# Expert tiles of two 128-row parts, each part with its own expert, and experts read into registers a tile ahead

## The chip, the cores and the metric

The kernel runs on one core of a Trainium2 chip. The metric is the device time of one launch in microseconds. Three runs of the kernel before took 1931.44, 1932.01 and 1937.31 us; the median is 1932.01.

## The reference

The program is a small stack over 8 sequences of 512 rows of 256 numbers, in float32: a cross attention with 16 heads, a transformer block with a mixture of experts, another cross attention and a gated feed-forward layer. The change lies in the mixture of experts alone. There are 8 experts and every row is sent to the 2 with the highest gate:

```python
probs = softmax(xf @ w_gate)                 # xf: 4096 rows of 256
top_w, top_i = top_k(probs, 2)
top_w = top_w / top_w.sum(-1)
for e in range(8):
    gate_e = sum(where(top_i == e, top_w, 0))
    he = gelu(xf @ w1[e] + b1[e])            # 256 -> 1024
    out = out + gate_e[:, None] * (he @ w2[e] + b2[e])   # 1024 -> 256
```

So 8192 pairs of a row and an expert go through two matrix products, 256 to 1024 and 1024 to 256.

## The kernel before, in words

The program is a row of phases; a barrier parts them. `phase_experts` is the sixth of seven. The phase ahead of it has sorted the rows by expert: each expert has a region of the scratch tensor `xs`, and each row's place (`slots`) is known; the last of the scattered writes are still issued by GpSimd at the start of `phase_experts` (L1646).

*Tiles.* The rows of an expert are cut into tiles of `TE` = 256 rows, the last one filled up with zero rows. How many rows an expert has is known only on the chip, so the program always runs the greatest number of tiles that can arise: 8192 / 256 + 7 = 39. VectorE works out, on the chip, which expert each tile has (`emap`) and at which row it begins (`in_row`), L1655 to L1676.

*Precision.* All weights of the experts lie in SBUF (`ew_to`) as a high and a low half in f16, and so do the activations. A product is the sum of three: high by high, high by low, low by high (`PRODUCTS`).

*One tile on TensorE.* The rows of a tile are transposed (`transpose`, L1772). `hidden(f)` (L1782), for f = 0 to 3, makes two chunks of 128 of the 1024 hidden units for all 256 rows: for each chunk, 3 products by 2 halves of the depth = 6 matmuls with a weight block as the stationary operand and 256 columns of x moving. `output(f)` (L1797) takes the same two chunks back to 256 numbers: for each 128-row half `t`, 2 chunks by 3 products = 6 matmuls with hidden activations stationary and a weight block of 256 columns moving. ScalarE applies gelu between them (L1760, 256 columns at a time) and VectorE splits the result into its halves (L1718, L1719), so `output` follows `hidden` by two groups:

```python
for f in range(FP):                          # body(s, q), L1818
    hidden(s, q, e, f)
    if f < 2: output(s - 1, 1 - q, before, f + 2)
    else:     output(s, q, e, f - 2)
    if f == 1: transpose(s + 1, 1 - q)
```

*Registers.* The tiles run in a loop on each engine (`tiles`, L1574): two tiles ahead of the loop, two to each turn, the odd one behind it. So the expert of a tile is a number in a register. `expert_of` (L1816) reads it from `emap` with `value_load`, which also checks that it is in range; each body reads the expert of its tile and that of the tile before. Every weight address, `ew_to[:, ds(e, 1), ...]`, is then an expression of that register. [...]

*Order and waits.* The order on each engine is written out by hand. `hidden` waits until the bank's former contents are read (`h_free`), `output` until the split halves are there (`hl_ready`), the first `output` of a tile also until VectorE has taken the former tile's result from the two output banks (`y_free`, `out_tile`, L1698). SP asks for x, the two biases and the stores (`load`, `store`, L1604 to L1624).

Of the kernel before, what the change touches and what calls it, by code (L numbers as in the profile page):

```python
# [6 lines left out]
F32 = mybir.dt.float32  # L7
# [24 lines left out]
TE = 256  # L32
# [3 lines left out]
TILES = CHOSEN * B * S // TE + E_N - 1  # L36
# [1496 lines left out]
def phase_experts(nc, c, scr, ew_to, ew_in, slots, hist, ones, xs_out, ys_tile, rows):  # L1533
# [3 lines left out]
    xf = [moving.take([P, DC, TE]) for p in range(2)]  # L1537
    hf = moving.take([P, FC, TE])
    hl = [c.sb(f"hl{p}", [P, 2, FC, TE], F16) for p in range(2)]
    xT = [c.sb(f"xT{p}", [P, 2, DC, TE], F16) for p in range(2)]  # L1540
    yo = [c.sb(f"yo{p}", [P, 2, D]) for p in range(2)]
    b2 = [c.sb(f"b2_{p}", [P, D]) for p in range(2)]
    b1 = [c.sb(f"b1_{p}", [P, FC]) for p in range(2)]
    NM = B * S // TE
    grid_i, grid = c.sb("grid_i", [P, NM], I32), c.sb("grid", [P, NM])
    tile_i, tile_f = c.sb("tile_i", [P, TILES], I32), c.sb("tile_f", [P, TILES])
# [3 lines left out]
    cmp = c.sb("cmp", [P, E_N, NM])  # L1550
    early = Arena(hl[1][:].rearrange("p r f t -> p (r f t)"))
    beyond, cmp2, cmp3 = (early.take(shape) for shape in ([P, CHOSEN * NT, E_N - 1], [P, TILES, E_N], [P, TILES, E_N]))
    ends = [c.sb(f"ends{k}", [P, E_N]) for k in range(2)]
    emap_f, emap = c.sb("emap_f", [P, TILES]), c.sb("emap", [P, TILES], I32)
    row_f, in_row, slot_f = c.sb("row_f", [P, TILES]), c.sb("in_row", [P, TILES], I32), c.sb("slot_f", [P, CHOSEN * NT])
    moved = c.sb("moved", [P, CHOSEN * NT])
    lng, lnb = c.sb("lng", [P, DC]), c.sb("lnb", [P, DC])
    ident = c.sb("ident", [P, P])
    zero = hl[0][:].rearrange("p r f t -> p (r f t)")[:, 0:4 * D].bitcast(F32)

    psX = [c.ps(f"psX{p}", [P, DC * TE]) for p in range(2)]
    psH = [c.ps(f"psH{k}", [P, 2, TE]) for k in range(4)]
# [11 lines left out]
    def tiles(eng, body):  # L1574

        for s in range(2):
            body(s, s)
        with eng.Fori(1, TILES // 2) as i:
            for q in range(2):
                body(i * 2 + q, q)  # L1580
        if TILES % 2:
            body(TILES - 1, 0)

    def zero_rows(eng, at):
        eng.dma_start(scr["xs"][ds(at, TE)].rearrange("(p h) d -> p (h d)", h=2), zero).then_inc(zero_out, 16)

    with nc.Block() as block:

        @block.sync
        def _(sp):  # L1590
# [13 lines left out]
            def load(s, q):  # L1604
                e = sp.value_load(emap[0:1, ds(s, 1)], min_val=0, max_val=E_N - 1)
                at = sp.value_load(in_row[0:1, ds(s, 1)], min_val=0, max_val=E_N * REGION * TE)
                if not (isinstance(s, int) and s < 2):
                    sp.wait_ge(x_ps, s - 1)
                    sp.wait_ge(h_free, (s - 1) * FC + 8)
                sp.dma_start(b1[q][:], scr["b1"][ds(e, 1)].rearrange("o p f -> p (o f)")).then_inc(xt_in[q], 16)  # L1610
                sp.dma_start(xt[q][:], scr["xs"][ds(at, TE)].rearrange("(h p) c -> p h c", p=P)
                             ).then_inc(xt_in[q], 16)
                return e

            def store(s, q):
                sp.wait_ge(y_free, s + 2)
                sp.dma_start(scr["ys"][ds(s * TE, TE)].rearrange("(h p) d -> p h d", p=P), yo[q][:]
                             ).then_inc(y_out[q], 16)

            def body(s, q):  # L1620
                e = load(s, q)
                if not (isinstance(s, int) and s < 2):
                    store(s - 2, q)
                sp.dma_start(b2[q][:], scr["b2"][ds(e, 1)].to_broadcast([P, D])).then_inc(b2_in[q], 16)  # L1624
# [8 lines left out]
        def _(pool):  # L1633
            pool.iota(grid_i[:], pattern=[[TE, NM]], base=0, channel_multiplier=0).then_inc(set_done, 1)
            pool.iota(tile_i[:], pattern=[[1, TILES]], base=0, channel_multiplier=0).then_inc(set_done, 1)
# [6 lines left out]
            pool.tensor_copy(grid[:], grid_i[:]).then_inc(set_done, 1)  # L1642
            pool.tensor_copy(tile_f[:], tile_i[:]).then_inc(set_done, 1)
# [7 lines left out]
        def _(dve):  # L1651
# [6 lines left out]
            link(dve.tensor_tensor(cmp[:], count[:].unsqueeze(2).to_broadcast([P, E_N, NM]),  # L1658
                                   grid[:].unsqueeze(1).to_broadcast([P, E_N, NM]), ALU.is_gt))
            link(dve.tensor_reduce(ntile[:], cmp[:], axis=AX.X, op=ALU.add))  # L1660
# [3 lines left out]
            while step < E_N:  # L1664
# [3 lines left out]
            link(dve.tensor_tensor(cmp2[:], tile_f[:].unsqueeze(2).to_broadcast([P, TILES, E_N]),  # L1668
                                   ends[z][:].unsqueeze(1).to_broadcast([P, TILES, E_N]), ALU.is_ge))
            dve.tensor_reduce(emap_f[:], cmp2[:], axis=AX.X, op=ALU.add)  # L1670
            link(dve.tensor_tensor(cmp3[:], cmp2[:], more[:].unsqueeze(1).to_broadcast([P, TILES, E_N]), ALU.mult))
            dve.tensor_scalar(emap[:], emap_f[:], float(E_N - 1), None, ALU.min).then_inc(map_ready, 1)
            link(dve.tensor_reduce(row_f[:], cmp3[:], axis=AX.X, op=ALU.add))
            link(dve.tensor_tensor(row_f[:], row_f[:], tile_f[:], ALU.add))
            link(dve.tensor_scalar(row_f[:], row_f[:], float(E_N * REGION), float(TE), ALU.min, ALU.mult))
            dve.tensor_copy(in_row[:], row_f[:]).then_inc(map_ready, 1)  # L1676
# [5 lines left out]
            link(dve.tensor_reduce(moved[:], beyond, axis=AX.X, op=ALU.add))  # L1682
            link(dve.scalar_tensor_tensor(out=slot_f[:], in0=moved[:], scalar=-float(TE), in1=slot_f[:], op0=ALU.mult,
# [14 lines left out]
            def out_tile(s, q):  # L1698
# [4 lines left out]
                dve.wait_ge(b2_in[q], (s - q) * 8 + 16)  # L1703
                for h in range(2):
                    dve.scalar_tensor_tensor(out=yo[q][:, h, :], in0=psY[h][:, 0:D], scalar=1.0 / WSCALE, in1=b2[q][:],
# [26 lines left out]
        def _(act):  # L1732
# [7 lines left out]
            def transposed(s, q):  # L1740
# [5 lines left out]
                for d in range(DC):  # L1746
                    last = act.activation(xf[q][:, d, :], psX[q][:, d * TE:(d + 1) * TE], ACT.Identity,  # L1747
# [20 lines left out]
        def _(pe):  # L1768
# [3 lines left out]
            def transpose(s, q):  # L1772
                pe.wait_ge(xt_in[q], (s - q) * 16 + 32)
                if not (isinstance(s, int) and s < 2):
                    pe.wait_ge(xf_ready, s - 1)
                for ch in range(DC):
                    for h in range(2):
                        last = pe.transpose(psX[q][:, ch * TE + h * P:ch * TE + (h + 1) * P],  # L1778
# [3 lines left out]
            def hidden(s, q, e, f):  # L1782
# [12 lines left out]
                last.then_inc(h_ps, 1)  # L1795

            def output(s, q, e, f):  # L1797
# [4 lines left out]
                for t in range(2):  # L1802
# [12 lines left out]
            def expert_of(s):  # L1815
                return pe.value_load(emap[0:1, ds(s, 1)], min_val=0, max_val=E_N - 1)  # L1816
# [784 lines left out]
```

## Time and profile before

The profiled execution took 1929.81 us; its span, first to last instruction, is 1928.0 us. The stage of the expert tiles lies between 1084 and 1525 us of it.

| engine | busy us | share of the span | instructions |
|---|---|---|---|
| TensorE, matmuls (PE) | 1691.6 | 88% | 13793 |
| TensorE, weight loads (PEld) | 1036.5 | 54% | 13794 |
| VectorE (DVE) | 1259.7 | 65% | 2258 |
| ScalarE (ACT) | 1079.0 | 56% | 2084 |
| GpSimd (POOL) | 579.1 | 30% | 487 |

Busy times run beside one another. Matmuls are pipelined, so a matmul's row shows longer than the time that it takes from the next one: a busy PE can still be waiting for instructions. The work of a sequencer (registers, branches, waits) is in none of these numbers; the answers for a single line list it, under PEldq for TensorE. Idle time whose end no other engine explains is put down to "issue".

### The profile page before, as it was taken

How to read it: one execution, taken by the hardware profiler on the slowest of the kernel's cores; microseconds unless marked ns; L12 is line 12 of the kernel's file. 1: busy time of each engine (PE TensorE's matmuls, PEld its weight loads, DVE VectorE, ACT ScalarE, POOL GpSimd, SP SyncE). 2: the span in 40 equal slices, each digit the busy share in tenths (PEclk: the TensorE clock that was granted, in tenths of full speed). 3: DMA queues.
4: the chain of work that ended last, by engine and by line, in shares of the span. 5: the costliest groups of instructions: out<-in, count | busy, mean ns of one | idle time of the engine just before them, and what ended most of it. 6: DMA issues, size and time to landing. Idle time of an engine off the chain costs nothing. (4 is left out here: it accounts for less than half of the span.)

```text
span 1928.0 us, 40032 instructions
## 1 busy us (share of the span) xinstructions
PE 1691.6 (88%) x13793; PEld 1036.5 (54%) x13794; DVE 1259.7 (65%) x2258; ACT 1079.0 (56%) x2084; POOL 579.1 (30%) x487
## 2 busy tenths in 40 slices
PE   7979888999899799999775599999999659999997
PEld 4642222222376344444464488888888535556555
DVE  6768878899376577778387255555555357666763
ACT  5527777888645277777552244444444235555552
POOL 5634699860052033333357200000000233222000
PEclk9988989999999699999886799999999869999999
DMA  6742666540134222110434212222221332222000
GB/s 222 242 146 71 208 207 207 187 129 21 47 105 123 67 58 81 50 48 27 199 124 164 85 55 61 57 60 55 63 60 55 118 132 70 86 77 65 33 12 22
DMA packets 111012, 188.08 MB, mean 98 GB/s; under 512 B 17041, under 2 KB 83617, under 8 KB 107041
## 3 DMA queue, kind: packets, MB, share of 16 engines
q1 hardware_dynamic: 104160, 168.52, 27.1%
q0 software_dynamic: 6144, 16.79, 2.6%
q8 instruction: 80, 1.31, 0.3%
q10 hardware_dynamic: 576, 1.05, 0.1%
q14 instruction: 52, 0.42, 0.1%
HBM read 112.12 MB, written 69.74 MB: 94 GB/s over the span
## 5 line engine op out<-in xcount | busy, mean ns | idle before, releaser
L1173 DVE TENSOR_REDUCE a_nm<-a_psS 128x2 f32<-128x1024 f32 (+1 forms) x384 | 434.4, 1175 | 57.4 <-PE a_psS L1023 46.1
L1153 ACT ACTIVATE a_prob<-a_psE 128x512 f32<-128x512 f32 (+2 forms) x660 | 337.1, 562 | 102.1 <-PE a_psE L1045 98.4
L1045 PE MATMUL a_psE<-wall 50*128 50x512 f16 (+3 forms) x1024 | 284.3, 352 | 28.3 <-DMA wall<-a_nrow 16.7
L1023 PE MATMUL a_psS<-wall 49*128 49x512 f16 (+4 forms) x1024 | 268.8, 364 | 30.1 <-DVE a_nm L1173 13.4
L1760 ACT ACTIVATE rows<-ex_psH,ex_b 128x256 f32<-128x256 f32 x312 | 130.8, 470 | 214.9 <-PE ex_psH L1791 214.9
L1791 PE MATMUL ex_psH<-ex_xT,wall 128*128 128x256 f16 x1872 | 232.1, 274 | 6.1 <-DVE ex_xT L1696 3.4
L1805 PE MATMUL ex_psY<-wall,ex_hl 128*128 x1872 | 229.8, 273 | 0.9 <-DVEq L1707 0.4
L1045 PEld LDWEIGHTS a_psE<-wall 50*128 50x128 f16 x1024 | 75.0, 95 | 265.2 <-ACT a_prob L1153 110.8
L2003 POOL DMA_INDIRECT la_yg<-s_ys,slots x64 | 64.0, 1000 | 474.2 <-POOLq L2512 455.7
L1791 PEld LDWEIGHTS ex_psH<-ex_xT,wall 128*128 x1872 | 182.6, 98 | 32.8 <-issue 11.1
L1805 PEld LDWEIGHTS ex_psY<-wall,ex_hl 128*128 128x128 f16 x1872 | 179.9, 98 | 31.4 <-issue 11.0
L1718 DVE CAST ex_hl<-rows 128x512 f16<-128x512 f32 x156 | 66.7, 427 | 180.6 <-ACT rows L1760 178.9
L1061 PE MATMUL a_psO<-a_prob,wall 128*32 128x512 f32 (+3 forms) x1576 | 168.3, 514 | 2.3 <-ACT a_prob L1153 0.7
L1153 ACT ACTIVATE wall<-a_psE 128x512 f32<-128x512 f32 x236 | 130.1, 603 | 28.6 <-PE a_psE L1045 26.9
L915 POOL TENSOR_SCALAR_AFFINE_SELECT a_prob<-a_prob 128x512 f32<-128x512 f32 x112 | 73.5, 656 | 163.3 <-ACT a_prob L1153 163.0
L939 POOL TENSOR_SCALAR xall<-xall 128x2048 f32<-128x2048 f32 (+2 forms) x20 | 99.6, 4981 | 59.4 <-DMA xall<-in_w 59.0
L1023 PEld LDWEIGHTS a_psS<-wall 49*128 49x128 f16 (+1 forms) x1024 | 71.5, 95 | 82.7 <-DVE a_nm L1173 53.4
L1719 DVE TENSOR_TENSOR ex_hl<-rows,ex_hl 128x512 f16<-128x512 f32 x156 | 108.1, 693 | 5.4
L1169 DVE TENSOR_REDUCE a_nm<-a_psS 128x4 f32<-128x1024 f32 x64 | 61.2, 958 | 50.1 <-PE a_psS L1031 50.1
L1031 PE MATMUL a_psS<-wall 64*128 64x128 f16 x1024 | 83.3, 224 | 0.0
L2010 POOL TENSOR_TENSOR la_var<-la_mv,la_eps 128x4 f32<-128x4 f32 x16 | 3.2, 202 | 255.7 <-DVE la_mv L2048 255.7
L1747 ACT ACTIVATE rows<-ex_psX,ex_lnb,ex_lng 128x256 f32<-128x256 f32 x78 | 39.8, 561 | 68.0 <-PE ex_psX L1778 68.0
(279 smaller groups left out, 2926.3 us busy)
## 6 DMA issues: line engine op xcount, KB each, us to landing
s_qk<-wall SPq DMA_DIRECT2D x32, 512.0 KB, 3.2
wall<-s_qk SPq DMA_DIRECT2D x128, 128.0 KB
xall<-in_w SPq DMA_DIRECT2D x16, 1024.0 KB, 12.0
s_ew<-xall SPq DMA_DIRECT2D x16, 1024.0 KB, 9.1
wall<-s_ew SPq DMA_DIRECT2D x14, 1024.0 KB, 10.7
rows<-s_xs SPq DMA_DIRECT2D x39, 256.0 KB, 2.6
s_ys<-ex_yo SPq DMA_DIRECT2D x39, 256.0 KB, 2.2
t_xin<-in_x SPq DMA_DIRECT2D x16, 512.0 KB, 4.1
```

What stands on the lines that cost most here:

```text
L915: pool.affine_select(out=diagonal, in_=diagonal, compare_op=ALU.is_ge, fill=0.0, base=0, pattern=[[0, len(own)], [0, heads_in], [1, P]], c ...
L939: pool.tensor_scalar(raw, raw, scale, None, ALU.mult).then_inc(prep_own, 1)
L1023: last = pe.matmul(psS[:, bank, col:col + n], Q6[s][at:at + SROWS, pr, t * P:(t + 1) * P], K6[s][at:at + SROWS, pr, 0:n], start=True, stop ...
L1031: last = pe.matmul(psS[:, banks(use) + x, col + t * P:col + n], idm[at:at + RT, u + 1 - x, :], cmq[at:at + RT, u + 1 - x, :], start=False, ...
L1045: last = pe.matmul(psE[unit % NE][:, col:col + w], K6[s][at:at + EROWS, pr, t * P:(t + 1) * P], Q6[s][at:at + EROWS, pr, S - w:S], start=T ...
L1061: last = pe.matmul(psO[c4 * HP:(c4 + 1) * HP, S - w:S], vall[:, at:at + HP], prob_of(G * NU + k)[:, col:col + w], start=t == 0, stop=t == ...
L1153: act.activation(prob_of(unit)[:, 0:w], psE[unit % NE][:, 0:w], ACT.Exp, scale=ESC).then_inc(p_ready, 1)
L1173: dve.tensor_reduce(nm[G % NM_BUF][:, t, :, i], psS[:, at:at + 2, 0:n], axis=AX.X, op=ALU.max, negate=True).then_inc(s_free, 1)
L1719: dve.tensor_tensor(hl[q][:, 1, two, :], hf[:, two, :], hl[q][:, 0, two, :], ALU.subtract).then_inc(hl_ready, 1)
L1760: act.activation(hf[:, f, :], psH[f // 2][:, f % 2, :], ACT.Gelu_apprx_tanh, bias=b1[q][:, f:f + 1], scale=1.0 / (WSCALE * XSCALE)).then_i ...
L1791: last = pe.matmul(psH[f][:, j, :], ew_to[:, ds(e, 1), 0, wp, at:at + P].rearrange("p o f -> p (o f)"), xT[q][:, xp, d, :], start=n == 0, ...
L1805: last = pe.matmul(psY[t][:, 0:D], hl[q][:, hp, fc, t * P:(t + 1) * P], ew_to[:, ds(e, 1), 1, wp, fc * D:(fc + 1) * D].rearrange("p o d -> ...
```

## The change

A tile is still 256 rows, but it is made of two parts of 128 rows, and each part has an expert of its own. `TE` becomes 128 and `TR` = 256; the rows of an expert are cut into parts of 128, at most 8192 / 128 + 7 = 71, so there are 36 tiles (72 parts). Tables, set-up and zero rows go by parts. SP reads four registers a tile and asks for x, b1 and b2 of each part by itself. `hidden` runs its six matmuls once for each part, with 128 moving columns and that part's expert; `output` takes the expert of each half; the gelu runs on 128 columns, since the bias differs. On TensorE the experts are no longer read at a tile's head: four held registers, two for each parity, are loaded during the tile before.

```diff
-TE = 256
+TE = 128
+TR = 2 * TE
-TILES = CHOSEN * B * S // TE + E_N - 1
+TILES = -(-(CHOSEN * B * S // TE + E_N - 1) // 2)
+PARTS = 2 * TILES
...
-                e = sp.value_load(emap[0:1, ds(s, 1)], min_val=0, max_val=E_N - 1)
-                at = sp.value_load(in_row[0:1, ds(s, 1)], min_val=0, max_val=E_N * REGION * TE)
+                experts = [sp.value_load(emap[0:1, ds(s * 2 + h, 1)], min_val=0, max_val=E_N - 1) for h in range(2)]
+                rows_at = [sp.value_load(in_row[0:1, ds(s * 2 + h, 1)], min_val=0, max_val=E_N * REGION * TE)
+                           for h in range(2)]
...
-                sp.dma_start(b1[q][:], scr["b1"][ds(e, 1)].rearrange("o p f -> p (o f)")).then_inc(xt_in[q], 16)
-                sp.dma_start(xt[q][:], scr["xs"][ds(at, TE)].rearrange("(h p) c -> p h c", p=P)
-                             ).then_inc(xt_in[q], 16)
+                for h in range(2):
+                    sp.dma_start(xt[q][:, h, :], scr["xs"][ds(rows_at[h], TE)]).then_inc(xt_in[q], 16)
+                for h in range(2):
+                    sp.dma_start(b1[q][:, h, :], scr["b1"][ds(experts[h], 1)].rearrange("o p f -> p (o f)")
+                                 ).then_inc(xt_in[q], 16)
...
-                    act.activation(hf[:, f, :], psH[f // 2][:, f % 2, :], ACT.Gelu_apprx_tanh, bias=b1[q][:, f:f + 1],
-                                   scale=1.0 / (WSCALE * XSCALE)).then_inc(h_free, 1)
+                    for h in range(2):
+                        part = slice(h * TE, (h + 1) * TE)
+                        last = act.activation(hf[:, f, part], psH[f // 2][:, f % 2, part], ACT.Gelu_apprx_tanh,
+                                              bias=b1[q][:, h, f:f + 1], scale=1.0 / (WSCALE * XSCALE))
+                    last.then_inc(h_free, 1)
...
-                    n = 0
-                    for wp, xp in PRODUCTS:
-                        for d in range(DC):
-                            at = d * FF + fc * P
-                            last = pe.matmul(psH[f][:, j, :],
-                                             ew_to[:, ds(e, 1), 0, wp, at:at + P].rearrange("p o f -> p (o f)"),
-                                             xT[q][:, xp, d, :], start=n == 0, stop=n == len(PRODUCTS) * DC - 1)
-                            n += 1
+                    for h, e in enumerate(experts):
+                        part = slice(h * TE, (h + 1) * TE)
+                        n = 0
+                        for wp, xp in PRODUCTS:
+                            for d in range(DC):
+                                at = d * FF + fc * P
+                                last = pe.matmul(psH[f][:, j, part],
+                                                 ew_to[:, ds(e, 1), 0, wp, at:at + P].rearrange("p o f -> p (o f)"),
+                                                 xT[q][:, xp, d, part], start=n == 0,
+                                                 stop=n == len(PRODUCTS) * DC - 1)
+                                n += 1
...
-                for t in range(2):
+                for t, e in enumerate(experts):
...
-            def expert_of(s):
-                return pe.value_load(emap[0:1, ds(s, 1)], min_val=0, max_val=E_N - 1)
+            held = [[pe.alloc_register(f"expert{q}{h}") for h in range(2)] for q in range(2)]
+            for q in range(2):
+                for h in range(2):
+                    pe.reg_load(held[q][h], emap[0:1, q * 2 + h:q * 2 + h + 1])
+
+            def experts_of(q):
+                return [pe.snap(held[q][h], min_val=0, max_val=E_N - 1) for h in range(2)]
+
+            def next_expert(s, q, h):
+
+                if not (isinstance(s, int) and s in (0, TILES - 1)):
+                    pe.reg_load(held[1 - q][h], emap[0:1, ds(s * 2 + 2 + h, 1)])
 
             def body(s, q):
                 pe.wait_ge(x_ready, s + 1)
-                e = expert_of(s)
-                if not (isinstance(s, int) and s == 0):
-                    before = expert_of(s - 1)
+                own, before = experts_of(q), experts_of(1 - q)
                 for f in range(FP):
-                    hidden(s, q, e, f)
+                    hidden(s, q, own, f)
...
                     else:
-                        output(s, q, e, f - 2)
+                        output(s, q, own, f - 2)
+                        next_expert(s, q, f - 2)
```

## Rows read from the trace of the kernel before

**Rows 1.** The page's costliest groups: instruction, count, busy us, mean ns, idle before.

```profile
L1791 PE MATMUL ex_psH<-ex_xT,wall 128*128 128x256 f16 x1872 | 232.1, 274 | 6.1 <-DVE ex_xT L1696 3.4
L1805 PE MATMUL ex_psY<-wall,ex_hl 128*128 x1872 | 229.8, 273 | 0.9 <-DVEq L1707 0.4
```

**Rows 2.** Windows view, expert stage: length, engines' busy us, granted clock, DMA share, GB/s.

```profile
1084.20:1524.50 440.30, 436.78 (x3896) 379.17 (x3896) 226.34 (x426) 189.39 (x426) 0.00 (x0) 1.00 0.20 56
```

**Rows 3.** Timeline of two tiles: start us, length us, engine, instructions, idle before.

```profile
1240.75 1.22 PEld L1791 LDWEIGHTS ex_psH<-ex_xT,wall 128*128 x12 [0.42 <-issue]
...
1243.40 1.47 PE L1791 MATMUL ex_psH<-ex_xT,wall 128*128 128x256 f16 x12
...
1244.99 0.84 ACT L1760 ACTIVATE rows<-ex_psH,ex_b 128x256 f32<-128x256 f32 x2 [1.77 <-PE ex_psH L1791]
1245.86 0.43 DVE L1718 CAST ex_hl<-rows 128x512 f16<-128x512 f32 x1 [1.46 <-ACT rows L1760]
1245.91 0.47 PEld L1778 LDWEIGHTS ex_psX<-ex_ident,rows 128*128 128x128 f32 x4
...
1246.32 0.69 DVE L1719 TENSOR_TENSOR ex_hl<-rows,ex_hl 128x512 f16<-128x512 f32 x1
1246.35 1.30 PEld L1791 LDWEIGHTS ex_psH<-ex_xT,wall 128*128 x12
...
1246.93 0.75 DVE L1705 SCALAR_TENSOR_TENSOR ex_yo<-ex_psY,ex_b 128x256 f32<-128x256 f32 x2
...
1247.95 1.21 PEld L1805 LDWEIGHTS ex_psY<-wall,ex_hl 128*128 128x128 f16 x12 [0.30 <-issue]
...
1251.78 1.30 PEld L1791 LDWEIGHTS ex_psH<-ex_xT,wall 128*128 x12
...
1263.27 1.22 PEld L1791 LDWEIGHTS ex_psH<-ex_xT,wall 128*128 x12 [0.43 <-issue]
```

**Rows 4.** Answers for single lines, whole run: count, ns min/median/max, first and last start.

```profile
L1791 PEldq FUSED_REGOPS  x1248: 46/46/56, 1084.1 to 1519.1; - x179
L1805 PEldq FUSED_REGOPS  x624: 46/46/60, 1089.0 to 1523.0; - x156
```

**Rows 5.** Answers for single lines, 1263.1 to 1266.45 us.

```profile
L1791 PEldq FUSED_REGOPS  x16: 46/46/46, 1263.2 to 1265.8; - x16
L1805 PEldq FUSED_REGOPS  x8: 46/46/60, 1264.3 to 1266.4; - x8
L1784 PEldq ALU_OP  x1: 32/32/32, 1264.8 to 1264.8; - x1
L1799 PEldq ALU_OP  x2: 32/34/36, 1264.2 to 1265.9; - x2
```

**Rows 6.** Answers for single lines, 1272.5 to 1274.2 us; the branch, whole run.

```profile
L1816 PEldq FUSED_REGOPS  x3: 42/151/151, 1272.7 to 1273.8; - x3
L1816 PEldq TENSOR_LOAD <-ex_emap x2: 302/306/309, 1272.8 to 1273.4; - x2
L1816 PEldq SEQ_ASSERT  x2: 18/18/18, 1273.3 to 1274.0; - x2
L1791 PEldq FUSED_REGOPS  x1: 56/56/56, 1274.2 to 1274.2; - x1
L1578 PEldq COMPARE_BRANCH  x18: 76/208/235, 1126.0 to 1508.9; - x18
```

**Rows 7.** Timeline of the last phase: sixteen transposes of 128 columns, f16.

```profile
1626.89 0.99 PEld L2389 LDWEIGHTS la_psT<-la_identh,la_yap 128*128 128x128 f16 x16
```

**Rows 8.** Groups by line and shape: one activation at two widths, mean ns.

```profile
L1153 ACT ACTIVATE a_prob<-a_psE 128x512 f32<-128x512 f32 x468 | 258.9, 602 | 79.0 <-PE a_psE L1045 75.8
...
L1153 ACT ACTIVATE a_prob<-a_psE 128x256 f32<-128x256 f32 x64 | 24.4, 381 | 17.0 <-PE a_psE L1045 16.8
```

**Rows 9.** Timeline of the stage's set-up.

```profile
1057.47 0.27 DVE L1676 CAST ex_in_row<-ex_row_f 128x39 int32<-128x39 f32 x1
...
1074.87 0.20 DVE L1690 CAST slots<-ex_slot_f 128x64 uint32<-128x64 f32 x1 [14.35 <-DMA s_xs<-rows,slots]
```

More of the change, by code:

```diff
@@ L1536, in phase_experts @@
     xt = [moving.take([P, 2, D]) for p in range(2)]
[L1537 to L1540, printed above, removed]
+    xf = [moving.take([P, DC, TR]) for p in range(2)]
+    hf = moving.take([P, FC, TR])
+    hl = [c.sb(f"hl{p}", [P, 2, FC, TR], F16) for p in range(2)]
+    xT = [c.sb(f"xT{p}", [P, 2, DC, TR], F16) for p in range(2)]
     yo = [c.sb(f"yo{p}", [P, 2, D]) for p in range(2)]
-    b2 = [c.sb(f"b2_{p}", [P, D]) for p in range(2)]
-    b1 = [c.sb(f"b1_{p}", [P, FC]) for p in range(2)]
+    b2 = [c.sb(f"b2_{p}", [P, 2, D]) for p in range(2)]
+    b1 = [c.sb(f"b1_{p}", [P, 2, FC]) for p in range(2)]
     NM = B * S // TE
-    grid_i, grid = c.sb("grid_i", [P, NM], I32), c.sb("grid", [P, NM])
-    tile_i, tile_f = c.sb("tile_i", [P, TILES], I32), c.sb("tile_f", [P, TILES])
+    grid, tile_f = c.sb("grid", [P, NM]), c.sb("tile_f", [P, PARTS])
     regions = c.sb("regions", [P, E_N])
@@ L1577, in tiles @@
             body(s, s)
-        with eng.Fori(1, TILES // 2) as i:
+        with eng.Fori(1, (TILES - 1) // 2) as i:
             for q in range(2):
                 body(i * 2 + q, q)
-        if TILES % 2:
-            body(TILES - 1, 0)
+        for s in range((TILES - 1) // 2 * 2, TILES):
+            body(s, s % 2)
     def zero_rows(eng, at):
-        eng.dma_start(scr["xs"][ds(at, TE)].rearrange("(p h) d -> p (h d)", h=2), zero).then_inc(zero_out, 16)
+        eng.dma_start(scr["xs"][ds(at, TE)], zero).then_inc(zero_out, 16)
     with nc.Block() as block:
@@ L1633, in _ @@
         def _(pool):
-            pool.iota(grid_i[:], pattern=[[TE, NM]], base=0, channel_multiplier=0).then_inc(set_done, 1)
-            pool.iota(tile_i[:], pattern=[[1, TILES]], base=0, channel_multiplier=0).then_inc(set_done, 1)
+            pool.iota(grid_i, pattern=[[TE, NM]], base=0, channel_multiplier=0).then_inc(set_done, 1)
+            pool.iota(tile_i, pattern=[[1, PARTS]], base=0, channel_multiplier=0).then_inc(set_done, 1)
             for e in range(E_N):
@@ L1667, in _ @@
                 z, step = 1 - z, step * 2
[L1668 to L1676, printed above, removed]
+            link(dve.tensor_tensor(cmp2, tile_f[:].unsqueeze(2).to_broadcast([P, PARTS, E_N]),
+                                   ends[z][:].unsqueeze(1).to_broadcast([P, PARTS, E_N]), ALU.is_ge))
+            dve.tensor_reduce(emap_f, cmp2, axis=AX.X, op=ALU.add)
+            link(dve.tensor_tensor(cmp3, cmp2, more[:].unsqueeze(1).to_broadcast([P, PARTS, E_N]), ALU.mult))
+            dve.tensor_scalar(emap[:], emap_f, float(E_N - 1), None, ALU.min).then_inc(map_ready, 1)
+            link(dve.tensor_reduce(row_f, cmp3, axis=AX.X, op=ALU.add))
+            link(dve.tensor_tensor(row_f, row_f, tile_f[:], ALU.add))
+            link(dve.tensor_scalar(row_f, row_f, float(E_N * REGION), float(TE), ALU.min, ALU.mult))
+            dve.tensor_copy(in_row[:], row_f).then_inc(map_ready, 1)
             link(dve.tensor_copy(slot_f[:], slots[:].rearrange("p k n -> p (k n)")))
@@ L1746, in transposed @@
                 for d in range(DC):
-                    last = act.activation(xf[q][:, d, :], psX[q][:, d * TE:(d + 1) * TE], ACT.Identity,
+                    last = act.activation(xf[q][:, d, :], psX[q][:, d * TR:(d + 1) * TR], ACT.Identity,
                                           bias=lnb[:, d:d + 1], scale=lng[:, d:d + 1])
@@ L1777, in transpose, with hidden @@
                     for h in range(2):
-                        last = pe.transpose(psX[q][:, ch * TE + h * P:ch * TE + (h + 1) * P],
+                        last = pe.transpose(psX[q][:, ch * TR + h * P:ch * TR + (h + 1) * P],
                                             xt[q][:, h, ch * P:(ch + 1) * P], ident[:])
                 last.then_inc(x_ps, 1)
-            def hidden(s, q, e, f):
+            def hidden(s, q, experts, f):
                 pe.wait_ge(h_free, s * FC + 2 * f + 2)
@@ L1833, in _ @@
             tiles(pe, body)
-            e = expert_of(TILES - 1)
+            own = experts_of(1 - TILES % 2)
             for f in (2, 3):
-                output(TILES - 1, 1 - TILES % 2, e, f)
+                output(TILES - 1, 1 - TILES % 2, own, f)
 def phase_last(nc, c, w, scr, xall, slots, gsel):
```

50 lines of the change are left out of this document (27 added, 23 removed).

## The prediction

> **What bounds the kernel now.** I read the page first, then the stretch of the expert tiles with the windows view, then one pair of tiles in the timeline, then the answers for single lines, which are the ones that also list what TensorE's sequencer does (PEldq). The page shows the two costliest TensorE lines of the stage, hidden (L1791) and output (L1805), with 1872 matmuls each [rows 1]. [...] 39 tiles in 440.3 us are 11.29 us a tile; in the loop a pair takes 1263.27 - 1240.75 = 22.52 us, 11.26 a tile [rows 3].
>
> Inside a tile the reader is to see an array that is fed without gaps: 12 weight loads in 1.30 us, so (1.30 - 0.10) / 11 = 0.109 us for a weight load with its 256-column matmul. A tile has eight such groups (4 hidden, 4 output), 96 x 0.109 = 10.5 us, and a group of four transposes of 0.47. What is left is 0.30 us ahead of the third output group and 0.43 at the entry of every second tile [rows 3].
>
> The view that decides this case is the sequencer's. Every expert address is a register expression, and each distinct address is made by one FUSED_REGOPS instruction ahead of its weight load or matmul: 1248 for the hidden lines and 624 for the output lines [rows 4], that is 32 and 16 a tile, 8 for a hidden group (2 chunks x 2 weight parts x 2 halves of the depth) and 4 for an output group (2 chunks x 2 weight parts; both 128-row halves use the same ones). Such a row shows 46 ns, but its spacing is what it costs. Between 1263.2 and 1266.4 us, where the sequencer runs ahead of the array, stand 16 + 8 address operations, two ALU_OPs of L1799 and one of L1784 (each group begins with one): 27 instructions, 26 intervals, 3.2 us, 0.123 us each, and some 36 pairs of weight load and matmul went out within the same time [rows 5]. So an address operation costs the sequencer 0.123 us (0.119 to 0.127 by the rounding of the ends) and the pairs next to nothing. Now: (48 + 8) x 0.123 = 6.9 us a tile plus the register loads below, against 11.26 us of array. The sequencer is hidden behind the array, and that cover is what the change spends.
>
> **The change, part by part.**
>
> *Fewer tiles.* 36 for 39. At the present pace that is 3 x 11.29 = 34 us less.
>
> *Hidden, two experts.* 12 pairs of 256 columns become 24 of 128. In the array a 128-column pair costs, by the last phase's f16 transposes (16 weight loads in 0.99 us), (0.99 - 0.10) / 15 = 0.059 us [rows 7]: 24 x 0.059 = 1.42 us a group against 1.31 now. In the sequencer each of the two experts needs its own four addresses for each chunk: 16 operations a group for 8.
>
> [...]
>
> *Output, two experts.* The 12 matmuls stay (1.31 us), but the two halves no longer share addresses: 8 operations for 4.
>
> *The sequencer's sum for one tile.* 4 x (16 + 8) address operations and 8 ALU_OPs: 104 x 0.123 = 12.8 us (12.4 to 13.2). The array needs 4 x (1.42 + 1.31) + 0.47 = 11.4. The order is turned round: the sequencer becomes the longer one, the array waits for its instructions in the hidden groups (16 x 0.123 + 0.1 = 2.07 us against 1.42), and nothing covers what else the sequencer does:
> - Register loads. Now two loads with their checks lie between 1272.7 and the first hidden address at 1274.2, about 0.7 us each, of which the load proper shows 0.30 and the operation that uses and checks the value 0.15 [rows 6]. They cost the array only the 0.43 us of every second tile [rows 3]. Afterwards two loads a tile stand amid the tile, without that check: 0.45 each, 0.9 us (0.7 to 1.4). In a stream that the sequencer bounds it does not matter where in the tile they stand.
> - Taking the four held registers as values at each tile's head: no row shows it. Between nothing and a check of 0.3 us each (1.2); I take 0.3, nearer the plain register operation.
> - Transposes: between one operation (0.1) and their array time (0.47): 0.35.
> - The branch shows 0.21 us once in two tiles [rows 6] and has register work around it: 0.2 a tile (0.1 to 0.3). The wait for x at the head: 0.1.
> - The wait of the third output group for the free output bank. Now the chain goes from the end of the second hidden group (1243.40 + 1.47 = 1244.87) over two activations of 256 columns, cast, subtraction and the two output operations to 1247.95, 3.08 us [rows 3]. Four activations of 128 take their place: 602 - 381 = 221 ns for 256 columns of ScalarE [rows 8], 0.11 for 128, so 0.42 - 0.11 = 0.31 each, 1.24 for 0.84, chain 3.5. Over that time the sequencer has an output group, the transposes and a hidden group, 1.08 + 0.35 + 2.07 = 3.5, of which the last pair's own latency goes off: 0.3 of wait, and 0.1 for the wait instruction (0.1 to 0.6 together).
>
> Sum: 12.8 + 0.9 + 0.3 + 0.35 + 0.2 + 0.1 + 0.4 = 15.05, say 15.0 us a tile; lower ends 13.5, and 16.5 towards the upper ones (all of them at once, 17.3, is unlikely).
>
> *ScalarE and VectorE.* ScalarE has 189.4 / 39 = 4.9 us a tile now [rows 2]; 16 x 0.31 for 8 x 0.42 adds 1.6, 6.5 in a tile of 15: hidden. VectorE's instructions keep their number and size, 5.8 us a tile.
>
> *SP's queue.* Seven transfers a tile for four, a second bias broadcast of 128 KB among them, with two more register loads; the transfers' share of 0.20 in the stage [rows 2] leaves room. Rows of x for the tile after next are asked for at a tile's head and used only after two hidden and two output groups, over 6 us later: hidden, with a few us to spare.
>
> *Set-up.* The tables grow from 39 to 72 entries, a few operations of VectorE by some 0.3 us each. They end at 1057.7, the scattered rows are there only at 1074.9 [rows 9]: hidden. SP then makes four register loads for two before the first transfer, and TensorE's first loads move ahead of the first wait; I put 1 us on the start.
>
> *All together.* 36 x 15.0 + 1 = 541 against 440.3: 101 us more. The profiled execution took 1929.8 us, so 2031; the median of the runs is 2.2 above the profiled one: **2032 us**. Range of this case alone: 13.5 us a tile gives 486 + 1, 47 more, 1979; 16.5 gives 594 + 1, 155 more, 2087.
>
> **Rivals.**
>
> *A, the sequencer binds* (above): 2032. For it: the counts and the spacing are both rows. Against it: how the held registers become addresses is not in this trace.
>
> *B, the array still binds: faster.* If the addresses of two experts were shared or made more cheaply, the array's 11.4 us and the 0.3 of the bank wait are left: 36 x 11.7 = 421, 19 less; with a pair at half a 256-column one (0.0545) 11.4, 410, 30 less: 1902 to 1913, say 1907. It decides where the sequencer's tile falls below 36 tiles' break-even of 440.3 / 36 = 12.2: the steps other than groups take 2.25 us, which leaves 10.0 us, 81 instructions, 73 addresses a tile for 96. For it: three tiles go and no matmul column is added. Against it: the two halves have different base registers, so nothing is there to share.
>
> *C, the weight loads bind the short matmuls.* A weight load shows 98 ns; if nothing of it is hidden, a hidden group takes 24 x 0.098 = 2.35 us and a tile 4 x (2.35 + 1.31) + 0.47 + 0.3 = 15.4 without any sequencer bound: 36 x 15.4 = 554, 2046 us, the same end by another way. Against it: 59 ns in the transposes [rows 7]. [...]
>
> [...]
>
> *E, little changes.* Some addresses shared, 12.2 us a tile: 1932.
>
> **How the numbers follow.** A 0.80, B 0.10, C 0.05, D 0.02, E 0.03. A decides the forecast, 2032. A's own range leaves about a tenth of A out; with B, D and E that is over two in ten, so I widen to 1965 to 2090. A measurement of this kernel tells about 0.3%, 6 us, from no change. Faster by more: B and a part of E, 0.11. Within it: 0.02. Slower: 0.87.
>
> **What would show it.** In the profile afterwards: FUSED_REGOPS of the hidden line 36 x 64 = 2304 and of the output line 36 x 32 = 1152, 0.12 us apart; weight loads of the hidden line on average 83 ns apart instead of 59, with gaps that end on "issue"; the stage some 540 us long, output groups at 1.31 or less. [...] The prediction is wrong if the number of address operations a tile does not double, or if they are spaced below 0.1 us once the array is not the longer one.

## The result and the profile after

The kernel after takes 2030.47 us (median of four runs, 2027.86 to 2031.59) against 1934.66 for the kernel before on the same chip: ratio 1.0494, 95% interval 1.0472 to 1.0517. Slower by 96 us; 2032 was forecast.

The spans of the two profiled executions are 1928.0 and 2028.3 us. The difference of 100.3 is parted at two marks, the first hidden matmul and the end of the last output group:

| stretch | before | after | difference |
|---|---|---|---|
| up to the first hidden matmul | 1084.2 | 1096.2 | +12.0 |
| the expert tiles | 440.3 | 528.3 | +88.0 |
| behind them | 403.5 | 403.8 | +0.3 |

The middle one is the change. The first one is not: of fourteen profiles taken for this study, those of the kernel before and what derives from it have their first hidden matmul at 1084.2, 1085.9, 1090.5, 1091.4, 1091.5, 1091.7 and 1098.7, those of the kernel after and its kin at 1085.3, 1085.4, 1086.5, 1090.4, 1091.5, 1092.9 and 1096.2 us. The phases ahead of the tiles differ by up to 14.5 us from one execution to the next, whatever the kernel. So the experiments below are read by the length of their stage of tiles, and the medians stand beside it.

The page's groups of TensorE after, with count, busy us, mean ns and idle time before; they answer to [rows 1]:

```profile
L1804 PE MATMUL ex_psH<-ex_xT,wall 128*128 128x128 f16 x3456 | 286.7, 223 | 25.0 <-issue 21.0
...
L1804 PEld LDWEIGHTS ex_psH<-ex_xT,wall 128*128 x3456 | 237.3, 97 | 82.6 <-issue 44.6
...
L1819 PE MATMUL ex_psY<-wall,ex_hl 128*128 x1728 | 213.0, 273 | 4.6 <-issue 0.2
```

36 x 96 hidden matmuls of 128 columns, 36 x 48 output matmuls as wide as before. The idle time is now ahead of the hidden ones, and what the page names of its end is "issue": no engine and no transfer is seen to release it.

The windows view of the stage, its ends rounded to 0.1 us (length, busy us of TensorE's matmuls and weight loads, VectorE, ScalarE, GpSimd, granted clock, DMA share, GB/s), which answers to [rows 2]:

```profile
1096.20:1624.60 528.40, 501.40 (x5324) 408.17 (x5324) 208.74 (x394) 219.25 (x682) 0.00 (x0) 1.00 0.21 53
```

The granted clock is 1.00 over the stage, as before. VectorE and ScalarE are busy about 40% of the stage each; neither is the bound.

The sequencer's address operations over the whole run (count, ns least/median/most, first and last start), which answer to [rows 4]:

```profile
L1804 PEldq FUSED_REGOPS  x2304: 46/46/51, 1096.2 to 1620.2; - x192
L1819 PEldq FUSED_REGOPS  x1152: 46/46/60, 1102.7 to 1623.9; - x192
```

64 and 32 a tile, the counts that were forecast. The timeline of one tile, weight loads alone (start, length, idle before), which answers to [rows 3]:

```profile
1306.16 0.47 PEld L1789 LDWEIGHTS ex_psX<-ex_ident,rows 128*128 128x128 f32 x4
...
1306.60 1.69 PEld L1804 LDWEIGHTS ex_psH<-ex_xT,wall 128*128 x24
...
1308.55 1.21 PEld L1819 LDWEIGHTS ex_psY<-wall,ex_hl 128*128 128x128 f16 x12 [0.26 <-issue]
...
1310.23 2.00 PEld L1804 LDWEIGHTS ex_psH<-ex_xT,wall 128*128 x24 [0.48 <-issue]
...
1312.35 1.21 PEld L1819 LDWEIGHTS ex_psY<-wall,ex_hl 128*128 128x128 f16 x12
...
1314.12 2.02 PEld L1804 LDWEIGHTS ex_psH<-ex_xT,wall 128*128 x24 [0.56 <-issue]
...
1317.49 1.89 PEld L1804 LDWEIGHTS ex_psH<-ex_xT,wall 128*128 x24
...
1320.72 0.36 PEld L1789 LDWEIGHTS ex_psX<-ex_ident,rows 128*128 128x128 f32 x3
```

From transposes to transposes 14.56 us, in a tile without the loop's branch. A hidden group spreads its 24 weight loads over up to 2.02 us, (2.00 - 0.10) / 23 = 0.083 us from one to the next, while the array can take them at 0.058 (below): it is fed as the addresses are made, which stand 0.127 us apart (next rows). The output groups run at the array's pace, 1.21. The two idle pieces of 0.48 and 0.56 stand where the register loads stand in the code, behind the first and the second output group of the tile; the second piece also holds the next tile's head.

The sequencer in the same tile: the sixteen address operations of the hidden group that begins at 1306.6, and the loads, the value at the head and the wait for the output bank between 1306 and 1320.6:

```profile
L1804 PEldq FUSED_REGOPS  x16: 46/46/46, 1306.2 to 1308.1; - x16
...
L1813 PEldq FUSED_REGOPS  x1: 42/42/42, 1308.2 to 1308.2; - x1
...
L1815 PEldq EVENT_SEMAPHORE  x1: 51/51/51, 1308.3 to 1308.3; - x1
...
L1840 PEldq FUSED_REGOPS  x2: 46/53/60, 1309.5 to 1313.3; - x2
L1840 PEldq TENSOR_LOAD <-ex_emap x2: 300/338/377, 1309.6 to 1313.4; - x2
L1835 PEldq FUSED_REGOPS  x1: 150/150/150, 1313.8 to 1313.8; - x1
```

Sixteen operations in 1.9 us, 15 intervals of 0.127: a row shows 46 ns, and the next one begins 127 ns behind its start. So the counts had to be multiplied by the spacing and not by the row's length. The row of the wait for the output bank (L1815) begins 0.1 us behind the start of the instruction before it: the sequencer did not stand there. Nor did it elsewhere: in this tile no row of the sequencer begins more than 0.13 us behind the end of the one before, and in the whole loop none more than 0.27; in the kernel before it stood about 1.8 us at the bank in nearly every tile (the row of that wait, L1801, begins 1.81 us or more behind the start of the row ahead of it in 38 of 39). The sequencer is at work from one end of the tile to the other, and the array waits for it.

### The profile page after: what moved, and what is told of

Its sections match the earlier page's. It is cut to its first block and busy times, and to the rows that moved or that the text cites. A ratio compares the mean times of both kernels' runs of the same rounds, so it can differ in the third digit from the quotient of the medians.

```text
span 2028.3 us, 44969 instructions
## 1 busy us (share of the span) xinstructions
PE 1763.6 (87%) x15221; PEld 1070.4 (53%) x15222; DVE 1243.2 (61%) x2225; ACT 1108.5 (55%) x2339; POOL 578.2 (29%) x487
## 5 line engine op out<-in xcount | busy, mean ns | idle before, releaser
L1155 ACT ACTIVATE a_prob<-a_psE 128x512 f32<-128x512 f32 (+2 forms) x660 | 337.0, 563 | 100.3 <-PE a_psE L1047 96.3
L1770 ACT ACTIVATE rows<-ex_psH,ex_b 128x128 f32<-128x128 f32 x576 | 164.0, 367 | 280.2 <-PE ex_psH L1804 280.2
L1804 PE MATMUL ex_psH<-ex_xT,wall 128*128 128x128 f16 x3456 | 286.7, 223 | 25.0 <-issue 21.0
L1804 PEld LDWEIGHTS ex_psH<-ex_xT,wall 128*128 x3456 | 237.3, 97 | 82.6 <-issue 44.6
L1726 DVE CAST ex_hl<-rows 128x512 f16<-128x512 f32 x144 | 61.5, 427 | 293.0 <-ACT rows L1770 293.0
L1819 PE MATMUL ex_psY<-wall,ex_hl 128*128 x1728 | 213.0, 273 | 4.6 <-issue 0.2
L1819 PEld LDWEIGHTS ex_psY<-wall,ex_hl 128*128 128x128 f16 x1728 | 155.7, 98 | 39.9 <-issue 10.7
L1727 DVE TENSOR_TENSOR ex_hl<-rows,ex_hl 128x512 f16<-128x512 f32 x144 | 99.7, 692 | 5.0
L949 POOL TENSOR_TENSOR xall<-xall 128x2048 f16<-128x2048 f32 (+2 forms) x20 | 75.8, 3788 | 1.7
```

What stands on the lines that cost most here:

```text
L1155: act.activation(prob_of(unit)[:, 0:w], psE[unit % NE][:, 0:w], ACT.Exp, scale=ESC).then_inc(p_ready, 1)
L1727: dve.tensor_tensor(hl[q][:, 1, two, :], hf[:, two, :], hl[q][:, 0, two, :], ALU.subtract).then_inc(hl_ready, 1)
L1770: last = act.activation(hf[:, f, part], psH[f // 2][:, f % 2, part], ACT.Gelu_apprx_tanh, bias=b1[q][:, h, f:f + 1], scale=1.0 / (WSCALE * ...
L1804: last = pe.matmul(psH[f][:, j, part], ew_to[:, ds(e, 1), 0, wp, at:at + P].rearrange("p o f -> p (o f)"), xT[q][:, xp, d, part], start=n ...
L1819: last = pe.matmul(psY[t][:, 0:D], hl[q][:, hp, fc, t * P:(t + 1) * P], ew_to[:, ds(e, 1), 1, wp, fc * D:(fc + 1) * D].rearrange("p o d -> ...
```

## The experiments

Theory: TensorE's sequencer makes one address operation for each distinct expert address, 0.12 us apiece, and their doubled number makes it the bound; that is what the 88 us come from. Rivals: the short matmuls themselves (weight loads not hidden behind 128 columns); the register loads' place.

| kernel | address operations a tile | tiles | stage us | us a tile | median us |
|---|---|---|---|---|---|
| before | 48 | 39 | 440.3 | 11.29 | 1934.7 |
| twin registers, output alone | 64 | 39 | 480.3 | 12.32 | 1975.6 |
| twin registers, hidden and output | 80 | 39 | 513.4 | 13.16 | 2010.2 |
| after | 96 | 36 | 528.3 | 14.67 | 2030.5 |
| after, one expert for both parts | 48 | 36 | 414.4 | 11.51 | 1909.5 |
| after, no register loads | 96 | 36 | 493.4 | 13.71 | 1981.8 |
| after, loads at the tile's head | 96 | 36 | 525.3 | 14.59 | 2025.7 |

### One expert for both parts

```diff
             def body(s, q):
+                own, before = experts_of(q), experts_of(1 - q)
+                own, before = [own[0]] * 2, [before[0]] * 2
                 pe.wait_ge(x_ready, s + 1)
-                own, before = experts_of(q), experts_of(1 - q)
...
-            own = experts_of(1 - TILES % 2)
+            own = [experts_of(1 - TILES % 2)[0]] * 2
```

The second part's registers are then used by nothing, and their loads are gone from the trace: the line L1840 has 34 register loads where the kernel after has 68.

> The kernel after, but both parts of a tile take the first part's expert, so the address operations are shared again (48 a tile instead of 96) and one register load a tile instead of two; 36 tiles and all 128-column matmuls stay. It leaves out the second part's own expert. Sequencer theory: the array is the longer one again, 4 x (1.42 + 1.31) + 0.47 + 0.3 = 11.7 us a tile, stage 421 us, 1912 us in all (up to 12 more if what the earlier phases lost in the kernel after belongs to it). Rival, weight loads bind the short matmuls: the stage stays at about 528 us and the time at about 2030.

One run: 1909.5 us, stage 414.4, 11.51 us a tile. Weight loads in the timeline:

```profile
1327.39 1.43 PEld L1804 LDWEIGHTS ex_psH<-ex_xT,wall 128*128 x24
1328.79 1.25 PEld L1819 LDWEIGHTS ex_psY<-wall,ex_hl 128*128 128x128 f16 x12
...
1332.30 1.21 PEld L1819 LDWEIGHTS ex_psY<-wall,ex_hl 128*128 128x128 f16 x12 [0.39 <-issue]
```

The same 128-column matmuls, and the array is full again: (1.43 - 0.10) / 23 = 0.058 us for a pair, the 0.059 that the last phase's transposes showed [rows 7]. The rival of the short matmuls falls. So does any other part of the change that this kernel keeps: its seven transfers a tile, its sixteen activations, its tables. The stage is 114 us shorter than in the kernel after; the register load that went with the addresses can be no more than the 35 us that both loads together are worth there (below).

What remains of idle time is the wait for the output bank, 0.39, longer than before's 0.30 [rows 3]. Four activations stand in its chain for two; that they are the reason was not tried by itself.

### Twice the addresses with the matmuls of before

```diff
+                pe.reg_mov(twins[k], e)
+                return [e, pe.snap(twins[k], min_val=0, max_val=E_N - 1)]
...
-                                             ew_to[:, ds(e, 1), 0, wp, at:at + P].rearrange("p o f -> p (o f)"),
+                                             ew_to[:, ds(experts[xp], 1), 0, wp, at:at + P].rearrange("p o f -> p (o f)"),
...
-                                             ew_to[:, ds(e, 1), 1, wp, fc * D:(fc + 1) * D].rearrange("p o d -> p (o d)"),
+                                             ew_to[:, ds(experts[t], 1), 1, wp, fc * D:(fc + 1) * D].rearrange("p o d -> p (o d)"),
```

> The kernel before, every matmul unchanged, but a second register with the same expert serves the high-by-low products of hidden and the second half of output: 48 + 32 = 80 address operations a tile instead of 48. Sequencer theory: 88 x 0.123 = 10.8 us, and 2.4 of loads, register copies, transposes, waits and branch, 13.2 us a tile, stage 515 us, about 75 us slower than before (2009). Rival, the array binds by its matmuls alone: nothing in the array changed, 1934 us.

One run: 2010.2 us; stage 513.4, 13.16 us a tile. The array has exactly the work of the kernel before, and 32 more address operations a tile, with the two register copies that they need (about 0.2 us a tile in the trace, 8 us in all), cost 73 us. The sum of the sequencer said 13.2 us a tile.

The milder dose, output alone (the hidden line keeps `e`):

> As the twin kernel, but in output alone: 32 + 32 = 64 address operations a tile, all matmuls as before. Sequencer theory: 72 x 0.123 = 8.9 us and 2.4, 11.3 us a tile, just where the array's 11.29 ends: 0 to 10 us slower than before (1934 to 1944). If an address operation always cost its 0.123 us on top of the array, 16 x 39 x 0.123 = 77 us slower; rival, array alone: 1934.

1975.57 us, ratio 1.0210 (1.0155 to 1.0264): 41 us slower, where the sum over a tile said 0 to 10. The miss shows more than the hits do. The timeline over two tiles, the pieces with idle time ahead:

```profile
1325.99 1.21 PEld L1805 LDWEIGHTS ex_psY<-wall,ex_hl 128*128 128x128 f16 x12 [0.30 <-issue]
...
1330.91 1.23 PEld L1791 LDWEIGHTS ex_psH<-ex_xT,wall 128*128 x12 [1.10 <-issue]
...
1338.04 1.21 PEld L1805 LDWEIGHTS ex_psY<-wall,ex_hl 128*128 128x128 f16 x12 [0.23 <-issue]
...
1343.40 1.27 PEld L1791 LDWEIGHTS ex_psH<-ex_xT,wall 128*128 x12 [1.54 <-issue]
```

and the sequencer ahead of the first of them, the operation that prepares the third output group and the wait for the free bank in it:

```profile
L1799 PEldq ALU_OP  x1: 32/32/32, 1324.4 to 1324.4; - x1
...
L1801 PEldq EVENT_SEMAPHORE  x1: 51/51/51, 1325.8 to 1325.8; - x1
```

The sequencer is done with the hidden group at 1324.4 and stands at the bank until 1325.8. The array works on meanwhile, it idles only 0.30 us ahead of the group at 1325.99, but when the wait ends the lead is gone. From there to the next tile's head are three groups, in each of which the array takes 1.31 and the sequencer about 1.08: a lead of 0.7 us, and then come two register loads with their checks and copies, 1.7 us (from 1329.1 to the first hidden address at 1330.8). The array waits 1.1 us there, 1.5 where the loop's branch is added. In the kernel before each of the two output groups among the three wins 0.5 us more, a lead of 1.7 us, which carries the 1.6 us of the loads; with the branch they are 2.1, and 0.43 is left at every second tile [rows 3]. By this reading the sum over the tile, 11.3 us for the sequencer and 11.29 for the array, does not tell whether the sequencer is hidden; the sums from each wait at which it stands to the next do.

To try this reading, VectorE empties the output banks ahead of its second split instead of behind it, in four kernels:

```diff
                 for f in range(FP):
+                    if f == 1 and not (isinstance(s, int) and s == 0):
+                        out_tile(s - 1, 1 - q)
...
                     if f == 1:
-                        if not (isinstance(s, int) and s == 0):
-                            out_tile(s - 1, 1 - q)
```

> The kernel with doubled address operations in output alone (64 a tile), and VectorE takes the former tile's result out of the output banks before it splits the second hidden pair instead of after it. Theory: that kernel lost about 40 us because TensorE's sequencer stood 1.3 us a tile at the wait for the free output bank, lost its lead there and then had nothing to hide the register loads at the next tile's head (array idle 1.1 to 1.5 us there). With the bank free earlier the wait goes, the lead lives through the tile, and the stage falls from 12.3 to about 11.3 us a tile: 35 to 40 us faster, 1938. Rival, an address operation costs time on top of the array: 10 us faster at most (the 0.26 us of the wait itself), 1966.

1954.10 us, ratio 1.0088 (1.0059 to 1.0118): 21 us back, between what the theory (38) and its rival (10) said. The stage fell from 480.3 to 459.3.

```profile
1326.18 1.30 PEld L1791 LDWEIGHTS ex_psH<-ex_xT,wall 128*128 x12
1327.49 1.30 PEld L1805 LDWEIGHTS ex_psY<-wall,ex_hl 128*128 128x128 f16 x12
...
1332.20 1.23 PEld L1791 LDWEIGHTS ex_psH<-ex_xT,wall 128*128 x12 [0.79 <-issue]
```

The array no longer idles ahead of the third output group, but the sequencer still stands (from 1326.1 to 1327.1 by the rounded rows of the same two lines), because the bank can't be emptied before the array is through with the former tile's last group: VectorE's two output operations begin at 1326.23. It stands some 0.9 us instead of 1.4, and the idle time at the tile's head went from 1.1 to 0.8. Some 10 of the 21 us are the array's wait at the bank (0.26 a tile), which the rival had too; the rest came back at the heads. Lead lost at the wait and idle time at the head moved together, as the reading wants; that the wait would go altogether was wrong.

### Where the register loads stand

> The kernel after without the register loads amid the tile; the experts of the first tiles serve all tiles (which weights are used is left out, the work is the same). Sequencer theory: a load with its address operation and gap takes 0.5 and 0.46 us of a stream that binds, 36 x 0.96 = 35 us faster than after, about 1996. If the place amid the tile hides the loads: unchanged, 2030.

The edit takes `next_expert(s, q, f - 2)` out of the body. One run: 1981.8 us; stage 493.4 against 528.3, 34.9 us less, 0.97 us a tile. That is the whole price of two loads that stand amid the tile: they are not hidden there. So 35 of the 88 us are loads that nothing covers any more, since the sequencer has become the bound; the address operations take the rest, and what the three tiles fewer saved besides. (The median fell by 49, of which some 10 are the phases ahead, which began the tiles at 1086.5 in this execution.)

> The kernel after with the two register loads moved from amid the former tile to the head of their own tile; same instructions, same count. Sequencer theory: where the sequencer binds the place does not matter, 2030 us within 6. Rival, the loads are hidden where they stand now: up to 36 x 0.96 = 35 us slower at the head, 2065.

The edit calls `next_expert` ahead of `experts_of` and loads `held[q]` for the present tile. 2025.66 us, ratio to before 1.0469 (1.0445 to 1.0493), the kernel after 1.0494; stage 525.3 against 528.3. The timeline has the idle time in one piece at the head in place of two amid the tile:

```profile
1309.68 2.02 PEld L1804 LDWEIGHTS ex_psH<-ex_xT,wall 128*128 x24 [1.02 <-issue]
...
1324.54 2.04 PEld L1804 LDWEIGHTS ex_psH<-ex_xT,wall 128*128 x24 [1.45 <-issue]
```

The place makes no difference beyond these 3 us, as the theory said.

> The kernel after with VectorE's earlier emptying of the output banks. Theory: in the kernel after the sequencer reaches that wait late and does not stand at it, so nothing changes: 2030 within 5. If the 0.3 us that the prediction put on this wait were there: 36 x 0.3 = 11 us faster, 2019.

2025.64 us, ratio 1.0458 (1.0427 to 1.0489); stage 525.6 against 528.3. The median lies within the 5 us that were given, and the stage is 2.7 us shorter where the rival asked for 11: in the kernel after the sequencer comes to that wait too late to stand at it (by its rows it stood there in 2 of 36 tiles, 0.1 us each), and the 0.3 us a tile of the prediction were not there.

### The held register alone, and what beats both kernels

```diff
-                e = expert_of(s)
...
-                    before = expert_of(s - 1)
+                e, before = expert_of(q), expert_of(1 - q)
...
                         output(s, q, e, f - 2)
+                        if f == 2 and not (isinstance(s, int) and s in (0, TILES - 1)):
+                            pe.reg_load(held[1 - q], emap[0:1, ds(s + 1, 1)])
```

> The kernel before with only the second half of the change: tiles of 256 rows with one expert, the next tile's expert read into a held register amid the present tile, one load a tile without its check. The array binds, so only the idle time at the entry of every second tile can go: 19 x 0.43 = 8 us faster than before, 1926. If another wait takes its place: 1934.

1929.09 us, ratio 0.9970 (0.9955 to 0.9986), 5 us faster, 8 were forecast; stage 433.4 against 440.3. Here the array is the bound, and with the loads amid the tile the idle time at the head is gone. The edit does three things at once (one load a tile for two, no check, a place amid the tile); which of them did it was not tried.

> The kernel with held registers and tiles of one expert, and VectorE's earlier emptying of the output banks. The array's idle 0.2 to 0.3 us a tile ahead of the third output group goes, 39 x 0.27 = 10 us faster than with held registers alone: 1919, 15 faster than the kernel before. If another wait stands behind it: 1929.

1921.58 us, ratio 0.9925 (0.9897 to 0.9953): 13 us faster than the kernel before (15 were forecast) and the shortest time of a kernel that leaves nothing out. Its timeline has no idle time left in a tile:

```profile
1335.61 0.47 PEld L1778 LDWEIGHTS ex_psX<-ex_ident,rows 128*128 128x128 f32 x4
1336.05 1.30 PEld L1791 LDWEIGHTS ex_psH<-ex_xT,wall 128*128 x12
1337.36 1.30 PEld L1805 LDWEIGHTS ex_psY<-wall,ex_hl 128*128 128x128 f16 x12
...
1346.53 0.47 PEld L1778 LDWEIGHTS ex_psX<-ex_ident,rows 128*128 128x128 f32 x4
```

10.92 us from transposes to transposes, about 96 x 0.109 + 0.44; the stage takes 427.0.

### Two experts only where there are two

```diff
+                with pe.If_eq(held[q][0], held[q][1]):
+                    groups(s, q, [own[0]] * 2, before, True)
+                with pe.Else():
+                    groups(s, q, own, before, False)
```

`groups` is the body's loop; with `True` its hidden groups run six matmuls of 256 columns for each chunk.

> The kernel after with a branch on TensorE at each tile's head: where both parts have the same expert (all tiles but those on a border between two experts, 7 at most), hidden runs 256 columns at once with shared addresses; else as in the kernel after. Sequencer theory: a same-expert tile has 32 + 8 + 16 = 56 address operations, 64 x 0.123 = 7.9 us and 2 to 2.5 of the rest, under the array's 11.3; 36 x 11.4 + 5 x 3.3 = 427 us of stage against 440 before: 1922 us, up to 12 more with the earlier phases' loss. Rival, each branch empties the sequencer's lead: 1 us a tile more, 1958 or above.

1946.02 us, ratio 1.0074 (1.0045 to 1.0104): by the ratios 81 us of the 96 are back, and it is still slower than before. The hidden line of 256 columns has 1584 weight loads, 33 tiles of 48, and that of 128 columns 288, 3 tiles of 96, so only 3 tiles hold two experts. The stage takes 455.5 us, 28 above the forecast, for three reasons. At five places in the program, the first time that TensorE jumps over the side that it does not take lasts 3.4 to 5.2 us (at 1094.3, 1108.2, 1126.6, 1143.5 and 1517.9 us), and the array stands 2.0 to 4.8 us behind each:

```profile
1108.11 1.30 PEld L1834 LDWEIGHTS ex_psY<-wall,ex_hl 128*128 128x128 f16 x12
1114.23 2.17 PEld L1802 LDWEIGHTS ex_psH<-ex_xT,wall 128*128 x12 [4.82 <-issue]
```

```profile
L1860 PEldq COMPARE_BRANCH  x69: 63/169/5242, 1085.2 to 1534.1; - x69
```

Behind the longest of these stands the granted clock had fallen as well: it is 0.57 between 1114 and 1118 us, and the twelve pairs of the line above take 2.17 us for 1.30. The array's idle time at the five jumps adds up to 19 us. The other two reasons lie in the tile: the wait for the output bank idles the array 0.5 to 0.6 us in most tiles (0.39 in the kernel with one expert), and the two branches 0.3 to 0.5 at the head of every second one. With VectorE's other order:

> The kernel with a branch at each tile's head, and VectorE's earlier emptying of the output banks. Its idle time at that wait, 0.5 to 0.6 us a tile, goes, and the 0.3 at every second tile's head with the kept lead: 36 x 0.55 + 17 x 0.3 = 25 us faster, 1921; the 14 us of the first three jumps over the branch's other side, 4 to 5 us each, stay.

1926.79 us, ratio 0.9952 (0.9928 to 0.9976): 19 us faster than with the branch alone, 25 were expected; stage 432.4. The jumps are there still, five of them, where the expectation counted three. Better than both kernels too; by its stage (432.4 against 427.0) it gains less than the simpler one above.

> The kernel before once more, for a second profile of the phases ahead of the expert tiles: if the 12 us by which they ran longer in the profile after are run-to-run spread, they lie anywhere between 1084 and 1096 us here; if they belong to the kernel, the first hidden matmul starts near 1084 here and in the twin and held kernels, and near 1096 in all that derive from the kernel after.

One run of 1936.54 us; the first hidden matmul at 1090.5, stage 441.2: the early phases' 12 us are spread, the stage repeats to 1 us.

## Why the prediction was right, and where its steps were off

- *The sequencer takes the array's place as the bound*: shown from both sides. Sharing the addresses, with the one load that goes with them, gives 114 us of stage back with all short matmuls kept; adding addresses, with two register copies, costs 73 us with all matmuls kept. And in the trace after the sequencer does not stand within a tile.
- *64 and 32 address operations a tile, 0.123 us each*: counts exact, spacing 0.127. The eight groups of the tile shown take the sequencer 12.9 us, forecast 12.8. (The 36 pairs that went out beside the operations counted in [rows 5] are 48 by the code, four groups of twelve; the spacing does not hang on them.)
- *Two loads a tile, 0.9 us, amid the tile or not*: 0.97, and the place is indifferent within 3 us.
- *The held registers as values, 0.3 us, and the wait for x, 0.1*: the value is one row of 150 ns a tile (L1835); with the wait ahead of it, 0.3 us pass from the last load's end to the first address.
- *0.059 us for a short pair in the array*: 0.058.
- *The wait for the output bank, 0.3 us and 0.1 for its instruction*: this term was mis-sized. The sequencer does not stand there; 0.1 is left. The chain was measured against a sum that made both sides 3.5 us, and the tie was decided the wrong way.
- *Transposes, 0.35 us*: too much. The sequencer needs 0.2 for them (1305.9 to 1306.1), since their array time passes while it makes the next addresses.
- *15.0 us a tile, 541 us of stage*: 14.67 and 528.3: the forecast is 12 us too high, for the most part by the wait and the transposes. That the time nevertheless came within 2 us of 2032 is chance: the phases ahead were 12 us longer in the profiled execution after than in the one before, which the sum did not contain.
- Rival B (the array binds, faster) needed shared addresses, and with these it is 1909.5, as its 1902 to 1913 said (the lower end is a slip in the sum: 4 x (1.31 + 1.31) + 0.47 + 0.3 is 11.25 us a tile, not 11.4, and gives 1897). C falls with 0.058 us. D was a lower clock through the stage: the granted clock is 1.00 over the stage after, and in no profile of this study is it below 0.98 over the stage, so no run shows what D would have cost.
- Of the experiments' forecasts, the milder dose (0 to 10 us, measured 41) failed by a sum over a whole tile, where a wait within it takes the sequencer's lead. The branch (1922 to 1934, measured 1946) failed in part by the same wait and more by the first jumps, which the sum did not contain.

## What to carry to other kernels

Count a loop's distinct register-made addresses and multiply them by the spacing of the sequencer's rows, and compare that with the array's time between two waits at which the sequencer stands, not over the whole turn (for the twin kernel the whole turn said 0 to 10 us, and 41 were measured). Here halving the columns of a matmul cost the array little, 1.43 us a hidden group for 1.30; an expert of its own for each half doubled the addresses. Where the sequencer was the bound, the place of the register loads made 3 us of stage; where the array was, one load amid the tile, without its check, for two at its head took 7 us off (433.4 for 440.3). Share what two operands have in common before cutting tiles finer: three fewer tiles, with everything else that the change brings but the second expert, were worth 26 us of stage here (440.3 against 414.4), and the second expert's addresses and load cost 114.

## What the runs showed of the hardware

- TensorE's register work, branches and waits stand in PEldq rows, and the page's counts leave the sequencers' rows out: in the kernel before 32416 of the span's 40032 instructions belong to the five engines, and the answers for L1791 and L1805 list 1872 PEldq rows beside their 3744 weight loads. TensorE's register loads, branches and waits are rows of 0.30 us (L1816), 0.21 (L1578) and 0.05 (L1801).
- The lead of TensorE's sequencer over the array hid register work: in the kernel before a lead of 1.7 us hid 1.6 us of loads, and of 2.1 us 0.43 showed. Standing at a wait for the output bank used the lead up: in the twin kernel, after 1.4 us of standing, the array idled 1.1 us at the next tile's head.
- At five places the first jump over one side of a branch took 3.4 to 5.2 us on TensorE; the other jumps of that line took 0.06 to 0.3. Why the first one is long was not tried.
- In the branching kernel the array stood idle for 4.8 us, and in the 4 us behind that the granted clock was 0.57; in the stage of the kernel after, where the array gets its weight loads up to 0.083 us apart, it was 1.00.
